# A two-layer attention and experts kernel: clears in the setup, a first stack copied within SBUF, masks moved to VectorE

**Profiler page.** How to read it: one execution, slowest core, us unless ns; L and a number is a source line. 1 busy time by engine, 2 the same in 40 slices (tenths; PEclk the granted TensorE clock), 3 DMA queues, 4 the chain that set the end, 5 groups by cost and what they waited for, 6 DMA issues and landing times. The chain is left out here.

```text
span 1136.0 us, 17855 instructions
## 1 busy us (share of the span) xinstructions
PE 962.1 (85%) x6250; PEld 767.3 (68%) x6250; DVE 612.3 (54%) x1783; ACT 472.5 (42%) x830; POOL 460.5 (41%) x432
## 2 busy tenths in 40 slices
PE   2699999977527999999980689999999779999996
PEld 1366676755416999999970356566666467888885
DVE  5576687876723333333334577766666424453544
ACT  1155555543203433433336145645556433433331
POOL 3534645356451332222336333444343525624332
PEclk9699999988857999999995799989999979999998
DMA  4343312310123333333103562432421010000001
GB/s 134 116 162 104 113 31 85 105 38 16 38 74 115 114 120 120 120 120 120 60 26 108 192 202 79 159 97 84 139 67 43 1 47 1 1 19 1 20 1 37
DMA packets 50023, 91.78 MB, mean 81 GB/s; under 512 B 7328, under 2 KB 22944, under 8 KB 49824
## 3 DMA queue, kind: packets, MB, share of 16 engines
q1 hardware_dynamic: 46880, 82.49, 21.6%
q0 software_dynamic: 3072, 8.39, 2.3%
HBM read 54.55 MB, written 36.31 MB: 80 GB/s over the span
## 5 line engine op out<-in xcount | busy, mean ns | idle before, releaser
L779 ACT ACTIVATE a_probs<-a_ps_b 128x512 f32<-128x512 f32 x320 | 187.9, 600 | 190.2 <-PE a_ps_b L843 185.7
L827 PE MATMUL a_ps_a<-a_k_st,a_q_st 128*128 128x256 f32 (+3 forms) x512 | 203.1, 439 | 18.0 <-DMA a_k_st<-scratch 16.6
L1047 DVE CUSTOM_DVE_ANT_0 a_masked_s<-a_ps_a,a_mask_f 128x512 f32<-128x512 f32 (+1 forms) x256 | 155.6, 622 | 97.3 <-PE a_ps_a L827 91.8
L477 POOL TENSOR_SCALAR_AFFINE_SELECT a_probs<-a_probs 128x512 f32<-128x512 f32 x128 | 80.5, 643 | 198.3 <-ACT a_probs L779 198.0
L827 PEld LDWEIGHTS a_ps_a<-a_k_st,a_q_st 128*128 128x128 f32 x512 | 101.4, 201 | 79.8 <-issue 42.9
L1647 POOL TENSOR_TENSOR w_lo<-w_raw,w_hi 128x2048 fp32r<-128x2048 f32 x16 | 74.1, 4629 | 173.9 <-ACT w_hi L1664 173.9
L843 PE MATMUL a_ps_b<-a_q_less,a_k_st 128*128 128x384 f32 (+3 forms) x512 | 138.6, 334 | 4.5 <-ACT a_probs L779 3.7
L843 PEld LDWEIGHTS a_ps_b<-a_q_less,a_k_st 128*128 128x128 f32 x512 | 90.7, 195 | 28.7 <-ACT a_probs L779 19.1
L867 PE MATMUL a_ps_pv<-a_probs,a_v 128*32 128x512 f32 (+3 forms) x1024 | 92.6, 460 | 12.5 <-POOL a_probs L477 12.5
L1862 POOL TENSOR_TENSOR dense_h_lo<-dense_mixed,dense_h_hi 128x512 fp32r<-128x512 f32 x40 | 52.1, 1304 | 103.3 <-ACT dense_h_hi L1919 103.3
L1712 DVE SCALAR_TENSOR_TENSOR exp_h_lo<-exp_ps_u,exp_h_hi 128x320 fp32r<-128x320 f32 x128 | 61.5, 491 | 58.7 <-ACT exp_h_hi L1673 57.9
(11 more groups left out here) (259 smaller groups left out, 2274.7 us busy)
## 6 DMA issues: line engine op xcount, KB each, us to landing
w_raw<-in_m_w SPq DMA_DIRECT2D x16, 1024.0 KB, 5.6
scratch<-a_hi SPq DMA_DIRECT2D x24, 512.0 KB, 2.8
scratch<-a_lo SPq DMA_DIRECT2D x24, 256.0 KB, 3.1
a_q_st<-scratch SPq DMA_DIRECT2D x64, 96.0 KB, 2.5
a_k_st<-scratch SPq DMA_DIRECT2D x64, 96.0 KB, 2.6
exp_rows<-dispatched SPq DMA_DIRECT2D x9, 640.0 KB, 3.9
results<-exp_out SPq DMA_DIRECT2D x8, 640.0 KB, 3.5
dispatched<-kept_sub SPq DMA_DIRECT2D x9, 512.0 KB, 2.9
```

The costliest lines, as they stand in the source:

```text
L477: nc.gpsimd.affine_select(out=blocks, in_=blocks, compare_op=ALU.is_ge, fill=0.0, base=0, pattern=[[0, HPG], [1, P]], channel_multiplier=- ...
L779: nc.scalar.activation(probs[:, k, :], ps_b[k % B_BANKS][:, :], ACT.Exp, scale=scale).then_inc(exps, 1)
L827: last = nc.tensor.matmul(ps[:, at:at + wd], q_st[t % STACKS][:, h // PER_TILE, i * P:wd], k_st[t % STACKS][:, h, 0:wd], start=True, stop= ...
L1047: nc.vector.tensor_tensor_reduce(masked_s[n % 2][:, 0:wd], ps[:, 0:wd], mask_f[:, SEQ - wd:SEQ], -1.0, -NEG, ALU.add, ALU.min, nmax[:, t % ...
```

**Timings so far.**

| what | value |
|---|---|
| median of 3 runs | 1137.62 us |
| the profiled execution's own time | 1137.67 us |
| its span | 1136.0 us |
| PE (TensorE matmul) busy | 962.1 us, 85% |
| PEld (weight load) | 767.3 us, 68% |
| DVE (VectorE) | 612.3 us, 54% |
| ACT (ScalarE) | 472.5 us, 42% |
| POOL (GpSimd) | 460.5 us, 41% |
| DMA | 91.78 MB, 50023 packets |

**Computes.**

```python
x = x + _layernorm(_L0_attn_ref(_layernorm(x), rms_w, wq, bq, wk, bk, wv, bv, wo, bo))
x = x + _layernorm(_L0_ffn_ref(_layernorm(x), Wg, w1, w2))
x = x + _layernorm(_L1_attn_ref(_layernorm(x), W_qkv, W_proj))
x = x + _layernorm(_L1_ffn_ref(_layernorm(x), gate_w, w_gate, w_up, w_down, sh_gate, sh_up, sh_down, se_gate_w))

# L0 attention: RMS norm, q, k, v with bias, rotary embedding of q and k, then
scores = einsum('bshd,bthd->bhst', q, k) / sqrt(16)      # L1: / sqrt(256), no bias, no rotation
probs = softmax(where(causal, scores, -inf))
out = einsum('bhst,bthd->bshd', probs, v).reshape(B, S, 256) @ wo + bo + residual
# L0 ffn: 8 experts, top 2, capacity 640: rows are dispatched to slots, relu(x @ w1) @ w2, and combined
# L1 ffn: 8 experts of width 128, top 2, dense, plus a gated shared expert
```

**Change tried.** The parts: (1) zeros and ones of layer 0's stacks, of `nm` and of `v` are written in the setup phase, by VectorE, GpSimd and ScalarE, and the weights that are needed later are loaded last; (2) in layer 0 the first stack is filled from `hi` and `lo` in SBUF by 24 transfers of 8 rows, and the DRAM pieces are stored between them for the later stacks; (3) the first transposes go row tile by row tile, and the order of the first operations on GpSimd and VectorE changes; (4) in layer 1 q and k of the first eight heads are projected, stored and loaded before the others, v comes between, and a root goes ahead of four gathers; (5) the two fills of a step with 256 columns per head get their causal mask on VectorE, by the operation that the wider fills use, in place of a mask matmul; (6) the first of the four P.V products of a step moves from the end of one step into the next, beside the second and fourth; (7) the last expert's result is stored in three pieces.

```diff
--- before.py
+++ after.py
@@ -143,9 +143,17 @@
 LAG = 3
 A_BANKS, B_BANKS, M_BANKS = 3, 2, 2
 STACKS = 3
-EARLY = {"qk": [P, KC, 4, P], "rms_w": [P, KC], "bias": [P, 4], "rot1": [P, SEQ], "rot2": [P, SEQ], "v": [P, KC, D],
-         "bias_v": [P, KC], "bias_o": [P, D], "o": [P, KC, D], "g": [P, KC, E0]}
+EARLY = {"qk": [P, KC, 4, P], "rms_w": [P, KC], "bias": [P, 4], "rot1": [P, SEQ], "rot2": [P, SEQ]}
+SECOND = {"v": [P, KC, D], "bias_v": [P, KC], "bias_o": [P, D], "o": [P, KC, D], "g": [P, KC, E0]}
 DEEP = 2 * TPB
+
+
+def stack_buffers(sb, rope):
+
+    q_tiles = HPG * (32 if rope else 64) // P
+    return {"q_st": [sb(f"q_st{i}", [P, q_tiles, SEQ], F32R) for i in range(STACKS)],
+            "k_st": [sb(f"k_st{i}", [P, HPG, SEQ], F32R) for i in range(STACKS)],
+            "v": sb("v", [P, 2, TPB, HEADS, VW]), "nm": sb("nm", [P, q_tiles, TPB, P], F32R)}
 
 
...
@@ -178,6 +186,11 @@
 
     t, k = (T - 1, s - LAG) if s >= LAG else (T - 2, s - LAG + MAXES)
     return (t, k) if 0 <= t < STEPS and k < PROBS else None
+
+
+def project_order(rope):
+
+    return (0, 1, 2, 3) if rope else (0, 2, 1, 3)
 
 
...
-    first = [("yt", 0, 0), ("yt", 0, 1)] + [("pr", 0, j) for j in range(4)] + [("v", 0, 0), ("v", 0, 1)]
+    first = [("yt", 0, 0), ("yt", 0, 1)] + [("pr", 0, j) for j in project_order(rope)]
+    values = [("v", 0, 0), ("v", 0, 1)]
+    first = first + values if rope else first[:4] + values + first[4:]
     final = [("ot", last, 0), ("ot", last, 1), ("out", last, 0), ("out", last, 1)]
...
             def load_stacks(t):
 
                 b, g = divmod(t, GROUPS)
-                if g == 0:
+                if g % SHARED == 0:
                     for i in range(2):
-                        sp.wait_ge(pieces_out[i], 16 * (b + 1) * PT)
+                        sp.wait_ge(pieces_out[i], 16 * b * PT + 32 * (g // SHARED + 1))
                 if t >= STACKS:
                     sp.wait_ge(b_full, (t - STACKS + 1) * PROBS)
-                else:
+                elif not rope:
                     sp.wait_ge(q_zeroed, t + 1)
                     sp.wait_ge(ones_in, (t + 1) * HPG)
...
+            def copy_rows(src, to, part):
+
+                for h in range(HPG):
+                    first = h * SLOT + ROWS.start + part * DIMS
+                    rows = (q_st[0][first:first + DIMS, 0, :], k_st[0][first:first + DIMS, h, :])[to]
+                    sp.dma_start(rows.bitcast(F32), src[h:P:TILE_HEADS, :].bitcast(F32)).then_inc(stacked[0], 16)
+
+            def copy_first_stack():
+
+                sp.wait_ge(pieces, 1)
+                copy_rows(hi[0], 0, 0)
+                copy_rows(hi[0], 0, 1)
+                copy_rows(lo[0], 0, 2)
+                store_pieces(0, 0)
+                sp.wait_ge(hi_done, 2)
+                copy_rows(hi[1], 1, 0)
+                copy_rows(hi[1], 1, 2)
+                sp.wait_ge(pieces, 2)
+                copy_rows(lo[1], 1, 1)
+                store_pieces(0, 1)
+
...
-            for j in range(PT):
-                store_pieces(0, j)
-            for t in range(STACKS):
+            if rope:
+                copy_first_stack()
+                for i in range(2):
+                    sp.wait_ge(pieces_out[i], 32)
+            else:
+                for at in range(2):
+                    store_pieces(0, at)
+                load_stacks(0)
+                for at in range(2, PT):
+                    store_pieces(0, at)
+            for t in range(1, STACKS):
                 load_stacks(t)
...
             if rope:
-                pool.wait_ge(keep["early_in"]["bias_o"], 16)
-                pool.wait_ge(y_first, TPB)
-                for i in range(STACKS):
-                    clear_rows(i)
+                first_root(0)
                 turn(0, 0)
                 lower(0, 0)
-                turn(0, 1)
-                lower(0, 1)
-                first_root(0)
                 first_root(1)
                 for i in range(TPB):
                     normalise(1, i)
                 route_tables()
+                pool.wait_ge(keep["early_in"]["bias_o"], 16)
             else:
                 for n in range(TPB + 1):
                     gather(n)
                 combine_root(0, 0)
-                for n in range(TPB + 1, 2 * TPB):
+                gather(TPB + 1)
+                combine_root(1, 0)
+                for n in range(TPB + 2, 2 * TPB):
                     gather(n)
-                combine_root(1, 0)
                 combine_root(0, 1)
                 combine_root(1, 1)
...
@@ -825,9 +867,9 @@
                 for h, i, at in max_work(k):
                     wd = (i + 1) * P
                     last = nc.tensor.matmul(ps[:, at:at + wd], q_st[t % STACKS][:, h // PER_TILE, i * P:wd],
-                                            k_st[t % STACKS][:, h, 0:wd], start=True, stop=(k < 8),
+                                            k_st[t % STACKS][:, h, 0:wd], start=True, stop=(k < 10),
                                             skip_group_check=True)
-                    if k >= 8:
+                    if k == 10:
                         last = mask(ps, at + i * P)
...
@@ -945,7 +985,14 @@
                 if name[0] in HALVED:
                     fill(name, 1)
 
-            for name in FIRST:
+            for i in range(TPB):
+                pe.wait_ge(y_first, i + 1)
+                for c in range(KC):
+                    last = nc.tensor.transpose(bank(("yt", 0, c))[:, i * P:(i + 1) * P], sub[:, i, c * P:(c + 1) * P],
+                                               ident[:, :])
+                    if i == TPB - 1:
+                        last.then_inc(m_full[FILL["yt", 0, c][0]], 1)
...
-                            if T < STACKS:
+                            if not rope and T < STACKS:
                                 pe.wait_ge(ones_in, (T + 1) * HPG)
-                            pe.wait_ge(stacked[T % STACKS], 16 * 2 * HPG * (T // STACKS + 1))
+                            pe.wait_ge(stacked[T % STACKS], 16 * 2 * HPG * (T // STACKS + 1)
+                                       + (16 * 4 * HPG if rope and T % STACKS == 0 else 0))
                         max_unit(T, s)
                     if prob_at(T, s):
                         prob_unit(*prob_at(T, s))
                     for name, half in FILLS_AT.get((T, s), ()):
                         fill(name, half)
                     if s == 2 and 0 <= T - 2 < STEPS:
+                        if (T - 2) % GROUPS == 0:
+                            emptied(pe, ("v", (T - 2) // GROUPS, 0))
+                            emptied(pe, ("v", (T - 2) // GROUPS, 1))
                         pe.wait_ge(masked, (T - 2) * 4 + 3)
+                        need(pe, pv_copied, T - 2)
+                        pv(T - 2, 0).then_inc(pv_done, 1)
                         pv(T - 2, 1)
                         pv(T - 2, 3).then_inc(pv_done, 1)
                     if s == 5 and 0 <= T - 2 < STEPS:
                         pe.wait_ge(masked, (T - 2) * 4 + 4)
                         pv(T - 2, 2).then_inc(pv_done, 1)
-                    if s == 9 and 0 <= T - 1 < STEPS:
-                        if (T - 1) % GROUPS == 0:
-                            emptied(pe, ("v", (T - 1) // GROUPS, 0))
-                            emptied(pe, ("v", (T - 1) // GROUPS, 1))
-                        pe.wait_ge(masked, (T - 1) * 4 + 1)
-                        need(pe, pv_copied, T - 1)
-                        pv(T - 1, 0).then_inc(pv_done, 1)
             for name in FINAL:
...
@@ -994,21 +1040,6 @@
                 nc.vector.memset(mask_f[:, 0:SEQ - P], 0.0).then_inc(mask_wide, 1)
                 nc.vector.tensor_copy(mask_f[:, SEQ - P:SEQ], mask_q[:, :]).then_inc(mask_wide, 1)
                 dve.wait_ge(mask_wide, 2)
-
-            def constants():
-                small_constants()
-                nc.vector.memset(nm[:, :, :, :].bitcast(F32), 0.0).then_inc(v_zeroed, 1)
-                nc.vector.memset(v[:, :, :, :, HD:VW], 0.0).then_inc(v_zeroed, 1)
-                dve.wait_ge(v_zeroed, 2)
-                nc.vector.memset(v[:, :, :, :, HD:HD + 1], 1.0).then_inc(v_ready, 1)
-
-            def stack_rows(i):
-
-                nc.vector.memset(q_st[i][:, :, :].bitcast(F32), 0.0).then_inc(q_zeroed, 1)
-                dve.wait_ge(cleared_rows, i + 1)
-                for h in range(HPG):
-                    base = h % PER_TILE * SLOT
-                    nc.vector.memset(k_st[i][base:base + SLOT, h, :].bitcast(F32), 1.0).then_inc(ones_in, 1)
 
...
+            def turn_first():
+
+                dve.wait_ge(rotated, 4)
+                dve.wait_ge(turned, 1)
+                nc.vector.tensor_tensor(part[1][:, 0, :], part[1][:, 0, :], part[1][:, 1, :], ALU.add).then_inc(turned, 1)
+
+            def lower_first():
+                dve.wait_ge(hi_done, 2)
+                dve.wait_ge(pieces, 1)
+                nc.vector.tensor_tensor(lo[1][:, :], part[1][:, 0, :], hi[1][:, :].bitcast(F32),
```

(133 more changed lines are left out.)

31 lines of the change are left out of this document (17 added, 14 removed).

**Predicted.** It took the waits before each layer's first scores and a gapless TensorE in the score steps as the limits. Savings of 8 + 9 + 7 + 1 = 25 us gave 1113 us, range 1104 to 1124.

**Effect.** Run time went down by 1.5%.

The change took 1121.82 us, the median of 4 runs (1119.32 to 1122.99), where the kernel before took 1138.57 us on the same chip (1136.16 to 1139.8): a ratio of 0.9846, with a 95% interval of 0.9815 to 0.9878. The profiled execution has a span of 1117.6 us where the one of before had 1136.0. The forecast was 1113 us in a range of 1104 to 1124, so the time lies in it, at its slow end: 25 us were forecast and about 17 came.

What follows compares the result with a forecast made beforehand.

Steps and rivals of the forecast that it cites:

- Layer 0's start: Way to the first layer's first scores: start near 41 us where it was 49.36 us, 8 us less.
- The store of the last expert's result: End of the experts: storing the last expert's result in pieces gives 1 us.
- Layer 1's start: Way to the second layer's first scores, at 647.08 us before: 9 us sooner, VectorE joining rows until about 638 us.
- a root that no longer queues behind gathers: Second layer: reciprocal root of the first rows, at 619.62 us with input ready at about 615.6, moves forward 3.9 us.
- a stack that waits for two stored pieces in place of four: Second layer: the stack's wait for two stored pieces instead of four gives about 4.9 us.
- transposing row by row: Second layer, before its first scores: transposes made row by row give 1 us.
- The first half: First layer: with the clears in a setup ending about 1 us later, VectorE's eviction starts near 22 us, not 29.6.
- The score steps: Every score step: four masks off TensorE, 0.05 to 0.13 us each, in 32 steps 6 to 17 us, counted as 7.
- The way to a slower kernel that was named: Score steps: VectorE's four short masked maxima and gathered P·V products become the wait, 1 us per step; 1143 us; slower 0.03.
- The late second stack: Second and third stacks come late; with 1 us lost in each of 32 steps this would give 1143 us.

**Why the prediction was right, and where its sum was off.**

**The main cause.** The kernel is faster by 16.8 us (1138.57 to 1121.82 us), and the largest part of it is that layer 1's attention reaches its first score 9.3 us sooner: 43.03 us after the phase's first load, where it was 52.35 us. With that part alone undone it took 52.34 us again, and the kernel 1127.7 us; in the traces 7.3 us of the lead are left at the last maxima of the layer. The second cause is nearly as large: the masks of the 256-column fills left TensorE. With them put back the score steps were 2.8 us longer over twelve steps of layer 0 and 3.2 us over layer 1, and the kernel took 1127.6 us. The rest is smaller. Layer 0's start is 2.3 us sooner (1.1 to 2.6 in the four kernels that share it). The store of the last expert's result goes in pieces: from VectorE's last copy of it to the next phase's first load it takes 2.6 us, where it took 4.0. And from layer 1's last maxima to the dense experts it takes 24.9 us, where it took 26.6; TensorE's wait for the last P.V products is 0.8 us there, where it was 2.9.

That the time lies in the range of 1104 to 1124 us is in part owed to the width of the range: of the 8 us forecast for layer 0's start 5.7 did not come.

**Layer 1's start: right.** The forecast was 9 us, from a root that no longer queues behind gathers (3.9 us forecast; 4.0 measured, from 24.9 to 20.9 us into the phase) and a stack that waits for two stored pieces in place of four. A forecast 1 us from transposing row by row did not show: the kernel with the old order and the new transposes reached its first score at 52.34 us, as the old one. The root and the two pieces were not undone one by one. What the forecast left out is that a lead at a first score need not last: the next fifteen steps took 232.8 us, where they took 230.2 us after the old start, and of a lead of 9.9 us at the first maxima 7.3 were left at the last. In the change the second step's maxima come 19.5 us after the first's, 16.8 us with the old start. One wait in it is plain: the second stack's loads are issued behind the stores of the third and fourth piece, the last lands 10.2 us after the layer's first score (3.8 us with the old start), and TensorE sits idle for 1.2 us and goes on 0.09 us after it has landed. TensorE also waits 1.2 us for ScalarE's probabilities in that step, which it does not with the old start; what brings that wait was not tried.

**Layer 0's start: the step that failed.** The forecast had VectorE evict the projections from about 22 us on in place of 29.6, once the clears sat in the setup, and counted 24 copies within SBUF, at about 0.4 us each, as equal to a store, a landing and eight loads. From that came 8 us. The first half was about right: eviction began at 23.76 us (the setup with its clears ended 2.3 us later and not 1). The term that was mis-sized is the copy: 0.63 us from start to start, 14.9 us for 24 of them in one queue, and scores started at 47.08 us, not at 41. With the first stack through DRAM again, and all else as in the change, scores started at 40.85 us and the kernel took 1113.4 us. That this is the very time forecast for both ways is in part luck: the kernel before took 1142.5 us on that occasion, so the gain there was 2.4%, where 2.2% was forecast. A price of about 0.4 us is what loads out of DRAM cost; the profile before has no transfer from SBUF to SBUF.

**What makes a copy dear.** Not its size, nor the number of packets: with loads of the same 8 rows from DRAM in place of the copies, and as many packets in all, each cost the same queue 0.33 us. Not the one queue alone: with half of the copies on ScalarE's queue, scores started at 44.50 us, but each copy then cost 0.70 to 0.93 us. So a transfer of 8 rows from SBUF to SBUF cost its queue about twice what one from DRAM did. Whether it is SBUF on both sides, or the source's rows that lie 16 partitions apart, was not tried apart.

**The score steps: right in kind, about right in size.** The forecast was 7 us, from 0.05 to 0.13 us for each of four masks in 32 steps; a mask was worth 0.06 us, and the masks 6 us in all, as measured by putting them back. In the trace of the change this is hidden: layer 0's steps are 3.0 us shorter and layer 1's not at all. In layer 1 the masks and the moved P.V product together shorten the fifteen steps by 2.4 us where the old start is kept (232.6 to 230.2 us), and the new start lengthens them again by 2.7. In layer 0 the lead over before grows from 2.7 us at the first maxima to 7.9 us at the thirteenth, and falls to 5.2 us at the sixteenth, in the steps that also carry the routing: these last three took 59.3 us in the change, 56.7 us before, and 57.5 to 57.9 us in five other kernels with the product moved, so 1.4 us or more of that loss is this one execution's. Of the 5.2 us that twelve steps of layer 0 gained, the masks put back alone cost 2.8 and the product put back alone 0.6 us; what the other 1.8 us are, the two parts together or something else in the change, was not tried.

**The way to a slower kernel that was named** (VectorE, with four short masked maxima per step in place of two long ones, and the gathered P.V products become the wait) came only in small part. In layer 0's first thirteen steps TensorE waited 2.0 us in three places for VectorE's maxima, where before it waited for none; it waited 0.5 us with the masks put back and not at all with the P.V product put back, so it takes both parts. The late second stack that was named with it cost 1.2 us in layer 1.

**What to carry to other kernels.**

Price a transfer by a row with the same kind of source and destination; the queue's time for each is what a train of small ones costs, and going through DRAM with a third of the transfers was 6 us faster here than staying in SBUF. Where four engines wait on one another at the start of a phase, look for the operand that the first unit of work really needs, and let only that be computed, stored and loaded first. And follow a lead past the point where it is won: part of it can be used up in the next steps.

**What the runs showed of the hardware.**

A transfer of 8 rows of 2 KB took 0.56 us of SyncE's queue from SBUF to SBUF (0.63 us on average from start to start), and 0.33 us from DRAM to SBUF; one of 24 rows from DRAM took 0.36 us (0.41 from start to start). With SyncE and ScalarE issuing such copies side by side each took longer, 0.70 us on SyncE and 0.76 to 0.93 us on ScalarE, so that 24 copies took 12.8 us from the first issue to the end of the last, where one queue took 16.0 us with two stores among them. Twice, in two kernels, TensorE stood idle for 2.9 us at the same place and then worked at the lower of its two clock levels (granted clock 0.50, 1.2 GHz): for about 3 us in one and for 20 us in the other.
